# A threshold search of ten rounds, scores chosen for two pairs at once, and extra products on TensorE

## What was changed

The search takes eight trials in its first round and seven in nine more, so the round of one trial is gone. `gmin` is taken in sixteen parts of four groups: one in each of the ten rounds, four while VectorE waits for the products on ties, two while it waits for the sum of kept groups. The scores of pairs 0 and 1 are chosen together ahead of the last stage, from the comparison of all scores that was already made (`src`); those of pairs 2 and 3 are chosen in the first pair as before, and the low parts of pair 1 move from weighting 4 to weighting 5. TensorE gets extra products whose result is not read: five behind the counts' sum in rounds 2 to 9, twelve behind the second transpose, fourteen ahead of the last stage.

```diff
-    DIGIT, DIGITS = 7, 10
-    TRIALS = DIGIT * DIGITS + 1
+    FIRST, DIGIT, DIGITS = 8, 7, 10
+    TRIALS = FIRST + DIGIT * (DIGITS - 1)
...
-                if i < MIN_PIECES:
-                    cut = slice(i * NG // MIN_PIECES, (i + 1) * NG // MIN_PIECES)
-                    route.add(V.tensor_reduce(gmin[:, cut], blocks[:, cut, :], AX.X, ALU.min))
+                least_of(i)
...
-            MIN_PIECES = 8
+            MIN_PIECES = 16
+
+            def least_of(piece):
+
+                cut = slice(piece * gmin.shape[1] // MIN_PIECES, (piece + 1) * gmin.shape[1] // MIN_PIECES)
+                route.add(V.tensor_reduce(gmin[:, cut], blocks[:, cut, :], AX.X, ALU.min))
+
             for i in range(DIGITS):
-                search(i, DIGIT)
-            search(DIGITS, 1)
+                search(i, DIGIT if i > 0 else FIRST)
...
+            for piece in range(DIGITS, DIGITS + 4):
+                least_of(piece)
             dve.wait_ge(tie_done, 1)
...
+            for piece in range(DIGITS + 4, MIN_PIECES):
+                least_of(piece)
             dve.wait_ge(rsum_done, 1)
...
-            def choose_pair(i, part):
-
-                choose(i, part, i * L, L, fsn[:, i * L:(i + 1) * L])
+            def choose_first():
+
+                s_i, equal_thr, f = scores[:, 0:PT], src[:, 0:PT], fsn[:, 0:PT]
+                V.tensor_tensor_scan(cum, const("ones")[:, 0:1].to_broadcast([P, PT]), equal_thr, ties_seen,
+                                     ALU.mult, ALU.add).then_inc(choose_step, 1)
+                dve.wait_ge(choose_step, 1)
+                V.tensor_copy(ties_seen, cum[:, PT - 1:PT]).then_inc(choose_step, 1)
+                V.scalar_tensor_tensor(equal_thr, cum, ties_wanted, equal_thr, ALU.is_le, ALU.mult).then_inc(choose_step, 1)
+                dve.wait_ge(choose_step, 3)
+                V.scalar_tensor_tensor(f, s_i, thr, equal_thr, ALU.is_gt, ALU.add).then_inc(choose_step, 1)
+                dve.wait_ge(choose_step, 4)
+                for i in range(2):
+                    cut = slice(i * L, (i + 1) * L)
+                    V.tensor_tensor(f[:, cut], f[:, cut], s_i[:, cut], ALU.mult).then_inc(fsn_ready, 1)
...
                     if first:
-                        if d == 1:
-                            choose_pair(1, 0)
-                            choose_pair(1, 1)
-                        if d == 2:
-                            choose_pair(1, 2)
-                            choose_pair(1, 3)
-                        if d == 3:
-                            choose_pair(1, 4)
-                        if d == 4:
+                        if d in (2, 3, 4, 6):
+                            choose_two(1, {2: 0, 3: 1, 4: 2, 6: 3}[d])
+                        if d == 5:
                             fs_low_pair(1)
-                            choose_two(1, 0)
-                        if d >= 5:
-                            choose_two(1, d - 4)
...
-            for part in range(5):
-                choose_pair(0, part)
+            choose_first()
             fs_low_pair(0)
             run_experts(dve, experts)
...
-                    if k == 7 and first:
+                    if k == 5 and first:
                         fs_high_pair(1)
...
+            def keep_busy(n):
+
+                for _ in range(n):
+                    M(bank[7][:], ones_half[:], sel[:, 0:PT], start=True, stop=True)
+
+            for i in range(DIGITS):
+                n_trials = DIGIT if i > 0 else FIRST
                 pe.wait_ge(cnt_ready, i + 1)
                 M(bank[0][:, 0:n_trials], ones_half[:], counts[:, 0:n_trials], start=True, stop=True).then_inc(cnt_summed, 1)
+                keep_busy(5 if 2 <= i < DIGITS else 0)
...
             T(bank[5][:, P:P + 1], row[:, 1, :], ident[0:1, 0:1]).then_inc(row_done, 1)
+            keep_busy(12)
             pe.wait_ge(rsum_ready, 3)
...
+            keep_busy(14)
             pe.wait_ge(whole_ready, 1)
             run_experts(pe, experts)
```

More of the change, by code:

```diff
@@ L142, in adaln_kernel @@
         gsum, gmin = sb("gsum", [P, NG]), sb("gmin", [P, NG])
-        trials, passed = sb("trials", [P, DIGIT], I32), sb("passed", [P, DIGIT + 1])
-        theta, counts = passed[:, DIGIT:DIGIT + 1], sb("counts", [P, DIGIT + 1], F16)
-        ge = sort_c[:, 0:7 * NG].rearrange("p (d q) -> p d q", d=7)
+        trials, passed = sb("trials", [P, DIGIT], I32), sb("passed", [P, FIRST + 1])
+        theta, counts = passed[:, FIRST:FIRST + 1], sb("counts", [P, DIGIT + 1], F16)
+        ge = sort_c[:, 0:FIRST * NG].rearrange("p (d q) -> p d q", d=FIRST)
         rc = sb("rc", [P, 44])
@@ L809, in search @@
             def search(i, n_trials):
-                digit = digits_c[:, i * DIGIT:i * DIGIT + n_trials]
+                before = FIRST + (i - 1) * DIGIT if i > 0 else 0
+                digit = digits_c[:, before:before + n_trials]
                 if i == 0:
@@ L822, in search @@
                     V.tensor_reduce(counts[:, 0:n_trials], ge[:, 0:n_trials, :], AX.X, ALU.add).then_inc(cnt_ready, 1)
-                if i < MIN_PIECES:
-                    cut = slice(i * NG // MIN_PIECES, (i + 1) * NG // MIN_PIECES)
-                    route.add(V.tensor_reduce(gmin[:, cut], blocks[:, cut, :], AX.X, ALU.min))
+                least_of(i)
                 dve.wait_ge(cnt_summed, i + 1)
-                route.then_wait(V.scalar_tensor_tensor(passed[:, DIGIT - n_trials:DIGIT], bank[0][:, 0:n_trials], float(BUDGET) - 0.5, tr,
+                route.then_wait(V.scalar_tensor_tensor(passed[:, FIRST - n_trials:FIRST], bank[0][:, 0:n_trials], float(BUDGET) - 0.5, tr,
                                                        ALU.is_ge, ALU.mult))
-                first = DIGIT - n_trials if i > 0 else 0
-                last = DIGIT + 1 if i > 0 else DIGIT
+                first = FIRST - n_trials
+                last = FIRST + 1 if i > 0 else FIRST
                 route.then_wait(V.tensor_reduce(theta, passed[:, first:last], AX.X, ALU.max))
-            MIN_PIECES = 8
+            MIN_PIECES = 16
+            def least_of(piece):
+                cut = slice(piece * gmin.shape[1] // MIN_PIECES, (piece + 1) * gmin.shape[1] // MIN_PIECES)
+                route.add(V.tensor_reduce(gmin[:, cut], blocks[:, cut, :], AX.X, ALU.min))
             for i in range(DIGITS):
-                search(i, DIGIT)
-            search(DIGITS, 1)
+                search(i, DIGIT if i > 0 else FIRST)
             above, equal = gw[:, 1, :], gw[:, 2, :]
@@ L882, in choose @@
                 if part > 0:
-                    dve.wait_ge(choose_step, n * 5 + (1, 2, 4, 5)[part - 1])
+                    dve.wait_ge(choose_step, n * 5 + (0, 1, 3, 4)[part - 1])
                 if part == 0:
@@ L896, in choose @@
                     V.tensor_tensor(f, f, s_i, ALU.mult).then_inc(fsn_ready, 1)
-            def choose_pair(i, part):
-                choose(i, part, i * L, L, fsn[:, i * L:(i + 1) * L])
+            def choose_first():
[11 more added lines that the diff above has]
+                    V.tensor_tensor(f[:, cut], f[:, cut], s_i[:, cut], ALU.mult).then_inc(fsn_ready, 1)
             def choose_two(b, part):
-                choose(b + 1, part, b * 2 * L, 2 * L, fsn[:, bass.ds(b % 2 * PT, PT)])
+                choose(b, part, b * 2 * L, 2 * L, fsn[:, bass.ds(b % 2 * PT, PT)])
             def fs_low_pair(i):
@@ L1304, in _ @@
             pe.wait_ge(later_in, 16)
-            for i in range(DIGITS + 1):
-                n_trials = DIGIT if i < DIGITS else 1
+            def keep_busy(n):
[3 more added lines that the diff above has]
+                n_trials = DIGIT if i > 0 else FIRST
                 pe.wait_ge(cnt_ready, i + 1)
                 M(bank[0][:, 0:n_trials], ones_half[:], counts[:, 0:n_trials], start=True, stop=True).then_inc(cnt_summed, 1)
+                keep_busy(5 if 2 <= i < DIGITS else 0)
             pe.wait_ge(tie_ready, 2)
@@ L1424, in shape_constants @@
     head[:96, 37:39] = batch[:, None] // 16 == np.arange(2)[None, :]
-    digits = np.concatenate([np.arange(1, 8, dtype=np.int32) << s for s in range(28, 0, -3)] + [np.ones(1, np.int32)])
+    digits = np.concatenate([np.arange(1, 9, dtype=np.int32) << 27] + [np.arange(1, 8, dtype=np.int32) << s for s in range(24, -1, -3)])
     digits = np.broadcast_to(digits.view(np.float32), (128, len(digits)))
```

## What the kernel has to compute

```python
x = x + ga * ssm_attention(h1)                      # first half, not touched here
h  = layernorm(x) * (1 + cb) + sb                   # 32 batches x 256 tokens x 128
# for each batch alone, T = 256 tokens, E = 64 experts, groups of G = 64, K = 16:
rs    = softmax(h @ Wr + br)                        # T x E
order = argsort(-rs, axis=0)                        # each expert's tokens, by score
gs    = sort(rs).reshape(T/G, G, E).sum(1)          # sums of the sorted groups
gmask = top_k(gs.reshape(-1), (T/G) * K)            # the best groups
fs    = where(mask_of(gmask, order), rs, 0)
fs    = fs / (fs.sum(-1) + 1e-6)
out   = einsum(silu(h@Wup+bup) * (h@Wgate+bgate) * fs, Wdown) + fs @ bdown
x = x + gb * out
```

## The kernel as it stood

| | |
|---|---|
| median of 3 runs | 888.83 us (888.02 to 889.49) |
| profiled execution, its own time | 888.5 us |
| profiled execution, span | 886.7 us |
| first trial comparison of the search starts | 572.63 us |
| search over, sums compared with the threshold found | 597.08 us |
| threshold known, all scores compared with it | 604.06 us |
| choice of pair 0's scores starts | 610.78 us |
| first product of the last stage on TensorE | 615.91 us |
| granted TensorE clock, 590 to 610 / 610 to 630 / 630 to 650 / after 650 us | 0.50 / 0.66 / 0.91 / 1.00 |

### Its profile

The page is one execution under the profiler, slowest core; times in us unless marked ns, Lnnn a source line. Parts: engine busy times, 40 slices in busy tenths (PEclk is TensorE's granted clock), DMA queues, the critical chain, the costliest instruction groups (busy, mean ns, idle before and its releaser), DMA issues.

```text
span 886.7 us, 15220 instructions
## 1 busy us (share of the span) xinstructions
PE 744.4 (84%) x3344; PEld 367.1 (41%) x3344; DVE 794.4 (90%) x1443; ACT 591.5 (67%) x1110; POOL 643.6 (73%) x579
## 2 busy tenths in 40 slices
PE   5889898599999999999999910013999999999998
PEld 3455555444444444444444400001444444444443
DVE  6999999699999999999999979986888888888874
ACT  4678787589999999999999910002454545545543
POOL 4445565479999999999999920000689888888886
PEclk9999999589999999999999965555899999999999
DMA  7410000025454545445454548200688889889830
GB/s 235 131 48 1 0 0 0 1 119 205 198 209 193 213 195 208 201 201 207 196 212 191 211 137 326 82 0 18 194 289 294 272 283 301 272 266 315 259 138 24
DMA packets 61665, 151.78 MB, mean 171 GB/s; under 512 B 6406, under 2 KB 27974, under 8 KB 61126
## 3 DMA queue, kind: packets, MB, share of 16 engines
q1 hardware_dynamic: 52646, 146.78, 46.0%
q10 hardware_dynamic: 8992, 4.71, 1.8%
HBM read 76.23 MB, written 71.30 MB: 166 GB/s over the span
## 4 chain that ended last, share of the span: by engine, by line
DVE 58%; PE 31%; issue 5%; ACT 3%; DMA 1%; DVEq 1%; POOL 0%; POOLq 0%; ACTq 0%; SPq 0%
DVE sort_a L686 19%; DVE high_banks L686 18%; PE low_banks L1382 6%; PE high_banks L1354 6%; PE high_banks L1359 5%; PE high_banks L1361 5%; PE high_banks L1360 5%; DVE sort_c L605 2%; DVE stat L588 2%; DVE state L626 1%; ACT exl L1082 1%; DMA sort_c<-sort_b 1%; DVE rstd L657 1%; DVE mv L595 1%; PE high_banks L1370 1%
## 5 line engine op out<-in xcount | busy, mean ns | idle before, releaser
L498 POOL TENSOR_TENSOR h_ring<-h_ring,s_scan 128x512 f32<-128x512 f32 x256 | 325.2, 1276 | 12.1 <-ACT h_ring L1113 5.6
L296 POOL TENSOR_TENSOR sort_b<-sort_a,sort_b 128x512 f16<-128x512 f32 x192 | 226.8, 1209 | 138.6 <-ACT sort_b L1145 135.6
L1145 ACT ACTIVATE sort_b<-sort_a 128x512 f16<-128x512 f32 x192 | 113.9, 624 | 134.7 <-DVE sort_a L970 126.7
L1107 ACT ACTIVATE s_scan<-low_banks,par 128x512 f32<-128x512 f32 x256 | 175.8, 687 | 1.0
L1113 ACT ACTIVATE h_ring<-low_banks,par 128x512 f32<-128x512 f32 x256 | 175.8, 687 | 0.8
L686 DVE TENSOR_TENSOR sort_a<-high_banks,sort_a 128x512 f32<-128x512 f32 (+21 forms) x181 | 169.6, 982 | 1.2
L686 DVE TENSOR_TENSOR high_banks<-high_banks,sort_a 128x768 f32<-128x768 f32 (+21 forms) x183 | 165.8, 933 | 1.7
L1382 PE MATMUL low_banks<-sort_c,sel 128*128 (+1 forms) x256 | 98.5, 387 | 9.4 <-DVE sort_c L911 5.7
L1281 PE MATMUL low_banks<-h_hi,up_hi 128*128 (+1 forms) x256 | 97.5, 381 | 0.7 <-ACT scores L1088 0.7
L1282 PE MATMUL low_banks<-h_lo,up_hi 128*128 (+1 forms) x256 | 97.5, 381 | 0.0
L1283 PE MATMUL low_banks<-h_hi,up_lo 128*128 (+1 forms) x256 | 97.5, 381 | 0.0
(11 more groups left out here) (241 smaller groups left out, 1245.3 us busy)
## 6 DMA issues: line engine op xcount, KB each, us to landing
gated_up<-h_ring SPq DMA_DIRECT2D x128, 512.0 KB, 2.6
h_ring<-gated_up SPq DMA_DIRECT2D x32, 512.0 KB, 4.3
h_hi<-gated_up SPq DMA_DIRECT2D x32, 512.0 KB, 4.5
h_lo<-gated_up SPq DMA_DIRECT2D x32, 512.0 KB, 4.6
xres<-in_x SPq DMA_DIRECT2D x32, 128.0 KB, 2.4
up_hi<-gated_up SPq DMA_DIRECT2D x8, 512.0 KB, 4.2
up_lo<-gated_up SPq DMA_DIRECT2D x8, 512.0 KB, 4.9
gate_hi<-gated_up SPq DMA_DIRECT2D x8, 512.0 KB, 5.3
```

Of the source, the lines that this page charges most:

```text
L296: ops.tensor_tensor(act_lo[:, k % RING, :], act[:, k % RING, :], act_hi[:, k % RING, :], ALU.subtract).then_inc(done, 1)
L498: nc.gpsimd.tensor_tensor(h, h, silu_up[:, k % 4, :], ALU.mult).then_inc(gated_up, 1)
L1107: A(silu_up[:, k % 4, :], bank[k % 2][:], ACT.Silu, bias=bup_c[:, k:k + 1], scale=1.0 / W_SCALE).then_inc(silu_done, 1)
```

## Measured

Faster: a run takes 0.87% less time than it did.

The changed kernel takes 881.02 us (median of 3 runs, 880.70 to 881.42) against 888.83 us: a ratio of 0.9913, with a 95% interval of 0.9890 to 0.9936. The profiled execution of the changed kernel took 881.02 us itself, with a span of 879.2 us.

What follows compares the result with a forecast made beforehand. VectorE was taken to set the pace where the change acts, up to 630.7 us, then TensorE to the end. The terms -2.8 + 0.7 - 4.3 - 1.7 - 0.8 = -8.9 us gave 880.0 us, range 875.5 to 884.5.

Steps and rivals of the forecast that it cites:

- The search: Search rounds: eight give back 0.2 us each, the dropped round about 1.3, the eighth trial costs 0.1: 2.8 us less.
- The six parts put behind the search: Parts of gmin moved behind the search: they fit in waits of 1.96 and 1.10 us there.
- The choice ahead of the last stage: Before TensorE can start: scores for 512 columns instead of 256, without the equality pass, cost some 0.7 us more.
- The small products: TensorE's small products in between: with smaller gaps and the fillers, perhaps 0.8 us come back.
- The first pair: First pair of the last stage: 4.3 us from an earlier release of TensorE and 1.7 us from its clock.
- the release: First pair: weighting that releases TensorE comes about 4.3 us earlier, by 2.4 us less choosing and a vanished 1.92 us wait.
- the clock: Behind the release: TensorE ran slow from 630.66 to about 634.2 us; some 1.7 us of that come back.
- The other side: Search and filler rows: products at 0.63 us each add 1 us per round and 4 us, ending near 892; slower 0.04.

Runs made afterwards that it cites:

- the kernel with thin passes: Changed kernel, but four of the five passes choosing scores of pairs 2 and 3 in the first pair work on 8 columns instead of 512: 878.72 us.

## Review

### Why the prediction was right, and where its sum was off

**The main cause.** The kernel got faster because VectorE, which sets the pace there, has less work and fewer waits ahead of the points where TensorE depends on it: 5.7 of the 8.0 us. The rest, 2.3 us, came from the extra products, which raise TensorE's clock where VectorE waits for its products. By stages of the traces, which add up to the whole: the search 2.85 us (the kernel with search and choice changed against the one with only the choice changed), the choice 2.83 us net (3.51 less in the last stage, 0.68 more ahead of it), the extra products 1.83 us in the small products between search and choice, and 0.50 us more in the last stage. Together 8.0 us of 314.07, and 7.8 us between the medians, 888.83 and 881.02.

**The search** was forecast at 2.8 us less and gave 2.89. Before, a round with a part of `gmin` lasted 2.38 us and one without 2.15; after, the rounds of seven trials last 2.15 to 2.17 with half a part in them. The round of eight trials takes 0.2 us more, where the forecast had 0.1. Halving worked because a part of 512 elements took 0.68 us and one of 256 takes 0.41, so a wait that was too short for the one holds the other. The Trainium skill ("VectorE: DVE Perf Modes", the section on the TRN2 errata) says that a VectorE instruction reading SBUF pays a fixed extra beside the time for its elements; the trace agrees, as half the elements save 0.27 us and leave 0.14 us that no element accounts for. The six parts put behind the search fitted into the waits there, as forecast: without extra products the threshold stage took 6.98 us with them, as it did before without them.

**The choice ahead of the last stage** was forecast at 0.7 us more and cost 0.68.

**The small products** were forecast at 0.8 us less and gave 1.9. This term was mis-sized. TensorE's granted clock was 0.50 from 590 to 610 us before, and 0.91 after; with it the first pair of products on ties fell from 0.69 to 0.43 us, and five such handovers stand one behind another between search and choice. Putting the extra products alone into the old kernel gave 1.83 us there, so the clock is the cause. The wait for them had stood in the old trace (1.96, 1.10, 0.46, 0.36 and 1.53 us); the prediction didn't add them up.

**The first pair** was forecast at 6.0 us less: 4.3 because VectorE's weighting that releases TensorE comes earlier (2.4 us less choosing, and a wait of 1.92 us for ScalarE gone), and 1.7 because TensorE's clock would be higher behind it. The last stage gave 3.93. Two steps failed.

First, the release: with the choice alone changed it came 3.18 us earlier, not 4.3. The wait did vanish, but the choosing ahead of the release did not get shorter. It took 4.28 us from start to start before and 4.35 after, because the scan over 512 columns and the pass behind it, for pairs 2 and 3, moved ahead of the release as the passes for pair 1 went. These passes are also dearer there: the scan took 1.88 us in the first pair and 1.28 ahead of the last stage, for the same 512 columns; no run tests why. What came in the place of the 2.4 us were 1.24 us that the prediction doesn't name: the low parts of pair 1, which moved behind the release.

Second, the clock: the prediction booked TensorE's slow stretch behind the release (0.50 from 630.5 to 634.0 us) as time to win back, but VectorE was close behind. With the extra products alone put into the old kernel that stretch ran at the full clock, and the last stage took 270.78 us instead of 270.79, as TensorE then waited for VectorE's weightings. With the choice alone changed, and no extra products, the stretch was gone too, and what lies behind the release got 0.33 us shorter, not 1.7. It is the same in the changed kernel: with 28 extra products instead of 14 the granted clock from 613 to 623 us was 1.00 instead of 0.83, and the last stage took 266.85 us instead of 266.86. With four of VectorE's choosing passes there cut to 8 columns as well, it took 264.68 us. What the extra products did give in the last stage is 0.50 us (266.86 with the extra products, 267.36 without), and 0.41 of it came at the very start, where VectorE waits for TensorE's first products.

**The other side**, extra products that delay the counts' sum, didn't come about. Five of them follow one another every 0.43 us at the low clock, and end just as the next counts are ready: a round took 2.16 us then, and 2.15 at the full clock; without them it took 2.16. The longer rows, twelve and fourteen, ended 0.65 and 3.32 us before TensorE's next needed product could start. The Trainium skill ("TensorE: Matmul & The Clock Gate", the section "Wait — 56ns, not 53.3ns?") gives 427 and 216 ns from start to start for 512 columns at the two clocks; the trace agrees, with 0.43 and 0.22 us.

So the total came within 1.1 us of the forecast because two errors, 1.1 us too little in the small products and 2.1 us too much in the first pair, partly cancelled. That part of the agreement is luck: the single terms were right for the search and for the choice ahead of the last stage alone.

### What to carry to other kernels

When passes of the pacing engine are moved, list for each release point which passes stand ahead of it before and after, and count both directions. A faster clock on another engine is worth what the pacing engine waits for it, and no more: here it paid in a string of tiny products that VectorE waited out one by one (1.8 us), and nothing where VectorE was the slower (0.01 us, when a slow stretch of 3.4 us there was made to run at the full clock). And compare stage by stage in the traces: the traces differed by up to 2.2 us ahead of the search, where all kernels do the same work, more than some of the effects sought.

### What the runs showed of the hardware

The length of the idle gap alone didn't tell whether TensorE's clock would be full after it. With 14 extra products the changed kernel idled 3.32 us, and its first products of the last stage still ran at the full clock (three in 0.81 us). The granted clock fell to 0.50 only at 614.1 us, while TensorE waited 0.89 us for a weighting, and was back at 1.00 at 617.5. With the same 14 products in the old kernel the gap was 2.64 us; the clock fell inside it, at 614.7 us, and the first three products took 1.44 us. With the same TensorE program and the same gap of 3.32 us, the clock was low for 3.4 us in the changed kernel's first pair and for 6.8 us in that of the kernel with thin passes. In the changed kernel it also fell at 600.4 us, among the small products, where TensorE had waited no longer than 1.08 us at a time since the last five extra products. With 28 products, ending 0.29 us ahead of the last stage, the clock stayed at 1.00 through the first pair in both kernels.
